# At the border from the factor stage to the sums stage: buffers credited earlier, first mask ahead of the second product, and the wait for the last stores moved to the last two loads

### What is the reference?

```python
scores = h_t @ att_wl
scores = scores[:, None] + (h_t @ att_wr)[None, :] + att_b[0]
adj_att = jax.nn.sigmoid(scores) * adj
support_t = jnp.einsum('ij,ijd->id', adj_att, local_t)
# local_t = logmap(h_i, h_j): 2 / lambda * artanh(|sub|) * sub / |sub|; the kernel computes
# artanh(...) / |...| for a pair once, as "factor", and uses it for (i, j) and for (j, i)
```

### Which lines change?

It does three things. The credit for the two sigmoid buffers moves from behind the last product to behind the last gap addition (the buffers lie over gap tiles 0 and 1), behind a wait for that addition. VectorE's order at the start becomes weigh 0, mask 0, weigh 1, weigh 2, mask 1 and on as before. SyncE's wait for the last factor stores moves from ahead of load 4 to ahead of load 126.

```diff
-            for b in range(2):
-                sp.wait_ge(s[f"factor_stored{b}"], stored_before(NFP + b))
             for n in range(NFIN, NCH * NP):
+                if n == NCH * NP - 2:
+                    for b in range(2):
+                        sp.wait_ge(s[f"factor_stored{b}"], stored_before(NFP + b))
                 load_factor(n)
...
                     add_gap(2 * p + 2)
                     add_gap(2 * p + 3)
+                if p == NPAIR - 2:
+                    dve.wait_ge(s["sum_ready"], NFP)
+                    dve.sem_inc(s["tile_weighed"], NSIG)
+                if p + 1 < NPAIR:
                     if 2 * p + 6 < NFP:
                         guard(2 * p + 6)
...
-            dve.sem_inc(s["tile_weighed"], NSIG)
...
             weigh(0)
-            for n in range(NCH * NP):
+            mask2(0)
+            weigh(1)
+            for n in range(1, NCH * NP):
                 if n + 1 < NCH * NP:
                     weigh(n + 1)
                 mask2(n)
```

### Where does the old version spend its time?

One profiled execution on the slowest core, in us unless ns is written; L12 is line 12 of the kernel. 1 busy time (PEld: TensorE's weight loads), 2 busy tenths in 40 slices (PEclk: granted clock), 3 DMA queues, 4 the chain that ended last, 5 costly groups with the idle time before them and its releaser, 6 DMA issues.

```text
span 1429.1 us, 24052 instructions
## 1 busy us (share of the span) xinstructions
PE 1288.4 (90%) x9467; PEld 942.1 (66%) x9467; DVE 1158.4 (81%) x1912; ACT 985.2 (69%) x1442; POOL 134.4 (9%) x93
## 2 busy tenths in 40 slices
PE   6999999999999999758888878479999999988997
PEld 5777777777777755442222222179999999637886
DVE  6787777777777623587999999889999999998994
ACT  6888888888888311165999999957888666555003
POOL 1000000000000000002555544300000000000000
PEclk9999999999999899968889999779999999999999
DMA  6555555555554000012344434676776776200002
GB/s 180 152 166 156 166 167 156 158 174 156 162 163 148 16 1 2 0 67 89 133 147 140 140 128 160 202 242 239 232 254 230 241 245 224 92 1 1 1 1 60
DMA packets 150510, 192.65 MB, mean 135 GB/s; under 512 B 9525, under 2 KB 121054, under 8 KB 149982
## 3 DMA queue, kind: packets, MB, share of 16 engines
q1 hardware_dynamic: 150206, 190.58, 41.5%
q0 software_dynamic: 192, 0.54, 0.1%
HBM read 147.02 MB, written 44.07 MB: 134 GB/s over the span
## 4 chain that ended last, share of the span: by engine, by line
PE 46%; DVE 25%; ACT 21%; issue 7%; DMA 1%; SPq 0%; DVEq 0%; ACTq 0%
PE PS L723 15%; PE PS L696 10%; PE PS L971 8%; DVE arena L2048 7%; PE PS L774 6%; DVE arena L2040 5%; ACT arena L1259 4%; ACT arena L1245 4%; ACT PS L1265 4%; ACT arena L1293 3%; ACT PS L1253 2%; PE PS L680 2%; DVE scal L1471 2%; PE PS L792 2%; DVE arena L1652 1%
## 5 line engine op out<-in xcount | busy, mean ns | idle before, releaser
L723 PE MATMUL PS<-A,arena 128*128 128x129 f32 x2048 | 260.1, 280 | 6.0 <-DVE arena L1652 6.0
L921 PE MATMUL PS<-T,arena 128*128 128x129 f32 x2048 | 246.9, 278 | 16.7 <-DVE arena L2048 16.6
L921 PEld LDWEIGHTS PS<-T,arena 128*128 128x128 f32 x2048 | 238.7, 194 | 19.7 <-issue 17.3
L723 PEld LDWEIGHTS PS<-A,arena 128*128 128x128 f32 x2048 | 238.7, 192 | 8.3 <-DVE arena L1652 5.8
L1293 ACT ACTIVATE arena<-arena,scal 128x512 f32<-128x512 f32 x256 | 170.3, 713 | 85.2 <-DVE arena L2040 84.4
L1652 DVE TENSOR_TENSOR arena<-arena,adjT 128x1024 f32<-128x1024 f32 x128 | 156.7, 1224 | 82.7 <-ACT arena L1123 82.3
L874 PE MATMUL PS<-T 128*128 128x512 f32 (+1 forms) x288 | 171.8, 681 | 42.9 <-DVE arena L1982 42.0
L696 PE MATMUL PS<-T 128*128 128x512 f16 x768 | 187.4, 380 | 0.0
L1642 DVE SCALAR_TENSOR_TENSOR arena<-arena,PS 128x1024 f32<-128x1024 f32 x128 | 156.2, 1220 | 19.6 <-PE PS L696 6.3
L1116 ACT ACTIVATE arena<-arena,scal 128x512 f32<-128x512 f32 x256 | 169.2, 710 | 0.0
L1123 ACT ACTIVATE arena<-arena,par 128x1024 f32<-128x1024 f32 x128 | 159.0, 1242 | 0.3 <-DVE arena L1642 0.3
(11 more groups left out here) (205 smaller groups left out, 1570.1 us busy)
## 6 DMA issues: line engine op xcount, KB each, us to landing
arena<-in_adj_dram SPq DMA_DIRECT2D x128, 512.0 KB, 3.6
A<-factor SPq DMA_DIRECT2D x128, 512.0 KB, 4.6
factor<-arena SPq DMA_DIRECT2D x136, 256.0 KB, 2.6
arena<-row_scalar SPq DMA_DIRECT2D x14, 256.0 KB, 4.1
A<-in_x_dram SPq DMA_DIRECT2D x4, 512.0 KB, 6.0
x_spill<-A SPq DMA_DIRECT2D x1, 2048.0 KB, 6.3
h_spill<-arena SPq DMA_DIRECT2D x4, 512.0 KB, 4.4
T<-h_spill SPq DMA_DIRECT2D x4, 512.0 KB, 5.1
```

The source lines that it names most:

```text
L723: last = nc.tensor.matmul(out_group(c, k), ring[n % NR][:, at:at + P], X1[:, J, :], start=(J == 0 and k in (0, KT - 1)), stop=(J == NT - 1 ...
L921: last = nc.tensor.matmul(out2(c)[:, k // 2, k % 2, :], wbuf[n % NW][:, at:at + P], Trow1[:, J, :], start=(J == 0 and k % 2 == 0), stop=(J ...
```

### What were the times without the change?

| what | value |
|---|---|
| time, median of 3 runs | 1429.45 us (1427.98 to 1429.47) |
| the profiled execution: its time, its span | 1430.79 us, 1429.1 us |
| mean granted TensorE clock | 0.951 |
| VectorE busy in 920 to 930, 930 to 940, 940 to 960 us | 5.65, 8.81, 16.12 us |
| TensorE matmul busy in the same stretches | 0.00, 3.78, 19.87 us |
| granted clock in the same stretches | 0.50, 0.50, 0.88 |
| VectorE, last product of the factor stage | 930.22 to 930.91 us |
| VectorE, weigh 0, weigh 1, mask 0 start | 931.78, 933.01, 934.15 us |

### What was expected?

The prediction took VectorE to bound the kernel in the sums stage. Earlier starts of weigh 4 and weigh 5 at the border summed to 2.2 to 4.5 us, likeliest 3.2, giving 1426.2 us, range 1424.6 to 1428.4 us.

### Did it help?

About level: a run takes 0.18% less time than it did.

The changed kernel takes 1428.03 us in the median of 22 runs (1426.79 to 1431.37), the kernel before 1430.95 us in 22 runs (1427.98 to 1436.47), among them the three shown ahead of the prediction. The ratio is 0.9982, with a 95% interval of 0.9975 to 0.9988: about 2.6 us (1.7 to 3.6) faster; the medians lie 2.9 us apart. That is clear of noise, and in size just short of 0.2%. The profiled execution took 1428.62 us, with a span of 1426.8 us.

A forecast was written before the change was run, and what follows sets the result against it.

The forecast's parts named there:

- the best chance: For the whole kernel's time: faster by over 0.2%, chance 0.55, against 0.41 for within 0.2% and 0.04 for slower.
- VectorE bounds the sums stage: VectorE is busy for all of 1000 to 1100 us, so a microsecond won before its last border stall reaches the end.
- The three stalls and their owners: At the border: ScalarE's first sigmoid waits 0.63 us for the credit, VectorE 2.23 and 1.74 us for mirrors 4 and 5.
- Load 4 issued behind weigh 0: At the border: load 4 issued at 932.4 us, landing near 937.2, sharing the DMA engines with load 3 and the last stores.
- The clock as the split between 2.2 and 4.5 us: At the border: weigh 5 starts 2.2 us earlier at half clock, up to 4.5 us earlier with TensorE's clock granted sooner.
- the lower end: At the border with TensorE at half clock: mirror 5 ends at about 944 us, weigh 5 starts 2.2 us earlier.
- the idle gap that was to go: TensorE's 0.83 us gap at the border was to vanish, which with its earlier start would have the clock granted sooner.
- The other side: Loads 4 and 5 delay load 3 and land late, the clock rises later: some 2 us lost, 1431.5 us; slower 0.04.

### Why was the prediction right in the mechanism and in the time, and wrong in the landing and in the best chance?

The words used here: weigh n and mask n are VectorE's two products of turn n of the sums stage, mirror n is TensorE's transpose of factor tile n, load n its way back from HBM. The border is the stretch from the start of VectorE's last guard in the factor stage, where nothing of the change has run yet, to the start of weigh 5. It took 30.06 us in the trace of before and 25.86 us in the trace of after. There are eight traces, of the two kernels and of six variants.

The main cause of the 2.6 us is the wait for the last stores. In the kernel before, SyncE issued load 4 only when the last factor store had landed, 20.2 us after the start of the last guard; the transpose of tile 4 (mirror 4) waited for it, and VectorE, which has no slack in the sums stage, waited for the transpose. With the wait moved to the last two loads, load 4 goes out at 16.3 us, when weigh 0 has freed its buffer. With this alone the kernel took 0.9988 (0.9978 to 0.9998) of the time before. With the earlier credit and the new order alone it took 0.9999 (0.9990 to 1.0008), and with all three 0.9982 (0.9975 to 0.9988). With TensorE at full clock from its first sums on, by added matmuls, the border took 25.8 us with the change and 28.5 us without it, of which at most 0.5 us belongs to the added matmuls.

**VectorE bounds the sums stage, so what is won before its last stall reaches the end: right.** From weigh 5 to the end it took 482.6 to 483.2 us in all eight traces, whatever the border did.

**The three stalls and their owners: right.** The trace of after shows the 0.63 us for the credit gone, the 2.23 us ahead of weigh 4 gone and the 1.74 us ahead of weigh 5 cut to 0.31 us. Weigh 0 started 0.61 us earlier, as said. TensorE's first sums were forecast 1.96 us earlier and came 1.71 us earlier: the 1.36 us that the trace of before has from the start of mask 0 to the first sums would have given 1.8.

**Load 4 issued behind weigh 0, landing 4.8 us later for the company in the queues: the issue right, the landing mis-sized.** It took 5.77 us, and 5.73 in the changed kernel with added matmuls, against 3.68 us when it was issued after the last store had landed. Issued 4.0 us earlier, it let mirror 4 start only 1.9 us earlier: half of the head start went into the longer landing, with the DMA engines full (383 GB/s from 936 to 937 us in after, where before's moved nothing at its issue). That it is the company of load 3 and the last stores is read from this and from the groups of landings, 3.5 to 4.3 us in the four kernels with the wait ahead of load 4 and 5.3 to 6.0 us in the four without. Mirror 4 was forecast to follow the first sums at once, 21.1 us into the border; it waited 0.65 us for the load and started at 22.1. It still ended at 23.2 us, as forecast, and that was luck: full clock had come and it took 1.1 us instead of 1.97. The Trainium skill, "DMA: Bandwidth & Descriptors", section "Queues, rings and completion order", says that on each DMA engine descriptors are consumed in ring order; the longer landing behind the earlier copies agrees. The Trainium skill, "DMA: Bandwidth & Descriptors", section "Anatomy of one DMA — SWDGE (gpsimd) path", gives a fixed 2.0 us and bytes at 436 GB/s for the software path, by which 512 KB would take an estimated 3.2 us alone; the load on SyncE's queue with nothing ahead of it took 3.68 us here.

**The clock as the split between 2.2 and 4.5 us: right in kind, the lower end mis-added.** In the trace of after full clock came 3.8 us after the first sums began, just as they ended, and mirror 4, the sums of turn 1 and mirror 5 took 3.79 us to weigh 5; in the trace of before full clock came 9.5 us after, and the same work took 6.10 us. The border was 4.20 us shorter between these two traces, inside the 3.7 to 4.5 us forecast for a clock granted sooner. For half clock throughout, the forecast let mirror 5 end near 944 us and called it 2.2 us; but behind 939.3 the 3.78 us of sums and 1.97 us of a mirror at half clock, as the trace of before has them, end at 945.05, which leaves 1.2 us. That the clock rises sooner because of the change is not shown: the idle gap that was to go was still 0.65 us, and with credit and order alone full clock came 4.3 us after the first sums began, with the wait alone 6.1, with only the old order put back in the changed kernel 5.4. The trace of before had the latest rise of all, and the prediction took its border for the typical one. The Trainium skill, "TensorE: Matmul & The Clock Gate", Part 1, says that the throttled state is the default and activity releases it, and gives the moment of the release a scatter of 0.5 us either way. The traces agree on the first, with a granted clock of 0.50 ahead of the first sums in these five; the moment scattered far more here, by the 3.8 to 9.5 us above.

**Why 2.6 us and not 4.2: not settled.** A time is the start of the last guard, the border, the 482.8 us behind weigh 5 and some 1.75 us between span and time. The last guard started at 916.2 us in the trace of before, the earliest of the eight, at 918.3 in the trace of after, and between 917.0 and 918.9 in the others. The difference of the two arose long before the change runs: at 646.3 us they are level within 0.1 us, and the guard that starts at 664.92 us in before starts at 667.03 in after, with a granted clock of 0.84 and 0.71 over 645 to 665 us. If the start is a matter of chance, its mean of 917.6 us and the median times leave a border of 28.8 us for before and 25.9 us for after, and the trace of before shows one about 1.2 us longer than usual. But the three latest starts, 918.3 to 918.9 us, all belong to kernels with the earlier credit; the mean of the four kernels with it is 918.2 us, of the four without it 917.0. If that is not chance, about 1.2 us of what the border gains is lost ahead of it. With one trace of each kernel neither account is shown.

**The time: inside the range, at its upper part.** Forecast 1426.2 us, measured 1428.03. The gain of 3.2 us was close (2.6, interval 1.7 to 3.6), with some luck, as it was taken between two ends of which one was mis-added and the other held in a single trace. The rest of the miss is the start, three runs with a median of 1429.45 us, where 22 runs have 1430.95. The best chance, 0.55, was on faster by over 0.2%; the ratio came out at 0.18%, on the side that had 0.41, with an interval that reaches to both. A median of three runs and one trace did not carry such a fine split.

**The other side, load 3 and loads 4 and 5 held up in the queue so that nothing is won: did not happen.** The longer landing took 2.1 us of a head start of 4.0, load 3 took 5.3 us to land as in before, and weigh 3 followed without idle time.

**The mask ahead of weigh 1: smaller than it looked.** TensorE's first sums started 1.7 us earlier, but with the store wait in place and only the credit and the order changed this became 2.3 us of idle time ahead of mirror 4. With only the old order put back in the changed kernel the border was 26.9 us against 25.9 and the ratio the same 0.9982. The credit by itself was not tried.

### What carries over to other kernels?

When a load stands behind a broad wait for stores, ask which loads read what those stores wrote, and put the wait there; the first tile that the next stage needs is then fetched while the last store is still landing. Count only part of the earlier issue as gain: here 4.0 us of head start gave 1.9 us, while the DMA engines were still busy with the stores and an earlier load. At a border where TensorE has been idle, read the clock in the trace before taking a stall's length as typical, and starting its work earlier pays only if the operand behind that work also comes earlier.

### What did the runs show of the hardware?

Full clock came 3.8, 4.3, 5.4, 6.1 and 9.5 us after the first sums began in the traces of five kernels without added matmuls, with nearly the same work of TensorE at that place (3.78 us of sums, then idle time of 0 to 2.3 us). In the two of them without any idle time there it came after 5.4 and 6.1 us. How long load 4 (512 KB) took from issue to landing split into two groups: 3.5, 3.7, 4.1 and 4.3 us in the four kernels that issued it when the last store had landed, 5.3, 5.7, 5.8 and 6.0 us in the four that issued it behind weigh 0. With the new order and the earlier credit alone it rose while TensorE was idle: there was no matmul from 940 to 942 us.

```profile
940.00:941.00 1.00, 0.00 (x0) 0.77 0.93 262
941.00:942.00 1.00, 0.00 (x0) 1.00 0.96 369
```

And what the added matmuls had warmed did not last over the wait for load 4: after 3.19 us idle at full clock, TensorE in the kernel before with 34 added matmuls fell to half clock at 942.8 us, after mirror 4 had begun, and the border was no shorter (30.01 us). In the changed kernel with the same matmuls it idled 1.15 us there and kept full clock.

```profile
942.00:943.00 1.00, 1.00 (x8) 0.92 0.96 365
943.00:944.00 1.00, 1.00 (x6) 0.50 1.05 346
```
